# A decoder layer's last stage: four rounding buffers, two clamps on GpSimd, a reordered VectorE and a last store in halves

## The edit

The rounded h has a buffer for each of the four batches, so ScalarE rounds all four ahead of any normalisation. GpSimd clamps batches 1 and 3, VectorE 0 and 2; each batch has a semaphore of its own for TensorE. GpSimd's program has both clamps ahead of the four powers. VectorE takes the residual of batch b + 1 ahead of the shift of batch b. Of the last batch, ScalarE normalises tiles 0 and 1 and VectorE tiles 2 and 3, and the two halves are stored by transfers of their own.

```diff
--- before.py
+++ after.py
@@ -147,7 +147,7 @@
         silu = PT_flat[:, 0:2 * S].rearrange("p (a n) -> p a n", a=2)
         xq_f = PT_flat[:, 2 * S:4 * S].rearrange("p (a n) -> p a n", a=2)
         xq_b = PT_flat[:, 4 * S:5 * S].bitcast(BF16).rearrange("p (a n) -> p a n", a=2)
-        hq_f = PT_flat[:, 5 * S:5 * S + 2 * IC * S].rearrange("p (a c n) -> p a c n", a=2, c=IC)
+        hq_f = PT_flat[:, 5 * S:5 * S + B * IC * S].rearrange("p (a c n) -> p a c n", a=B, c=IC)
 
 
         ring = es.enter_context(nc.psum_tensor("ring", [P, G, 512], F32))
@@ -202,12 +202,13 @@
         xq_ready, xqT_psum, xqT_ready = sem("xq_ready"), sem("xqT_psum"), sem("xqT_ready")
         gscale_ready = sem("gscale_ready")
         gu_psum, silu_ready, h_ready = sem("gu_psum"), sem("silu_ready"), sem("h_ready")
-        hscale_ready, hround, hq_ready = sem("hscale_ready"), sem("hround"), sem("hq_ready")
+        hscale_ready, hround = sem("hscale_ready"), sem("hround")
+        hq_ready = [sem(f"hq_ready{b}") for b in range(B)]
         down_psum = sem("down_psum")
         res3_ready, var3_ready, rstd3_ready, shift3_ready, y_ready, stored = (
             sem("res3_ready"), sem("var3_ready"), sem("rstd3_ready"), sem("shift3_ready"), sem("y_ready"),
             sem("stored"))
-        round_ready = sem("round_ready")
+        round_ready, y_half_ready = sem("round_ready"), sem("y_half_ready")
 
         PREP = 24
         FPREP = 3
@@ -370,10 +371,15 @@
             sp.dma_start(wd_raw[:, :], w_down).then_inc(fw_in, 16)
             guard(2)
             guard(3)
-            for b in range(B):
+            for b in range(B - 1):
                 sp.wait_ge(y_ready, b + 1)
                 sp.dma_start(out[b].rearrange("(t p) d -> p t d", p=P), X[:, b * T:(b + 1) * T, :]).then_inc(stored, 16)
-            sp.wait_ge(stored, 16 * B)
+            rows = out[B - 1].rearrange("(t p) d -> p t d", p=P)
+            sp.wait_ge(y_half_ready, 1)
+            sp.dma_start(rows[:, T // 2:T, :], X[:, NT - T // 2:NT, :]).then_inc(stored, 16)
+            sp.wait_ge(y_ready, B)
+            sp.dma_start(rows[:, 0:T // 2, :], X[:, NT - T:NT - T // 2, :]).then_inc(stored, 16)
+            sp.wait_ge(stored, 16 * (B + 1))
 
         @block.gpsimd
         def _(pool):
@@ -463,13 +469,21 @@
                 elif kind == "stats2":
                     pool.wait_ge(var2_ready, n + 1)
                     pool.tensor_tensor(rstd2[:, :], mv2[:, :, 1], neg_half[:, 0:T], ALU.pow).then_inc(rstd2_ready, 1)
-            for b in range(B):
-
+
+            def last_rstd(b):
                 mv3, rstd3 = ((mv1, rstd1), (mv2, rstd2))[b % 2]
                 pool.wait_ge(var3_ready, b + 1)
                 if b >= 2:
                     pool.wait_ge(y_ready, b - 1)
                 pool.tensor_tensor(rstd3[:, :], mv3[:, :, 1], neg_half[:, 0:T], ALU.pow).then_inc(rstd3_ready, 1)
+
+            for b in (1, 3):
+                hq = HQ[:, :, b * S:(b + 1) * S]
+                pool.wait_ge(hround, b + 1)
+                after(pool.tensor_scalar(hq, hq_f[:, b, :, :], ROUND, QMAX, ALU.subtract, ALU.min))
+                pool.tensor_scalar(hq, hq, -QMAX - 1.0, None, ALU.max).then_inc(hq_ready[b], 1)
+            for b in range(B):
+                last_rstd(b)
 
         @block.scalar
         def _(act):
@@ -574,19 +588,15 @@
 
             def h_steps(b):
 
-                if b >= 2:
-                    act.wait_ge(hq_ready, b - 1)
-                nc.scalar.activation(hq_f[:, b % 2, :, :], HF[:, :, b * S:(b + 1) * S], ACT.Identity,
+                nc.scalar.activation(hq_f[:, b, :, :], HF[:, :, b * S:(b + 1) * S], ACT.Identity,
                                      bias=round_col[:, 0:1], scale=xscale[:, 3:4]).then_inc(hround, 1)
 
-            h_steps(0)
-            h_steps(1)
             for b in range(B):
-
-                if b + 2 < B:
-                    h_steps(b + 2)
+                h_steps(b)
+            for b in range(B):
+
                 act.wait_ge(shift3_ready, b + 1)
-                for t in range(T):
+                for t in range(T if b < B - 1 else T // 2):
                     xt = X[:, b * T + t, :]
                     last = nc.scalar.activation(xt, xt, ACT.Identity, bias=shift3[:, b % 2, t:t + 1],
                                                 scale=(rstd1, rstd2)[b % 2][:, t:t + 1])
@@ -901,16 +911,18 @@
             def h_quant(b):
                 hq = HQ[:, :, b * S:(b + 1) * S]
                 dve.wait_ge(hround, b + 1)
-                after(v.tensor_scalar(hq, hq_f[:, b % 2, :, :], ROUND, QMAX, ALU.subtract, ALU.min))
-                v.tensor_scalar(hq, hq, -QMAX - 1.0, None, ALU.max).then_inc(hq_ready, 1)
-
-            def last_norm(b):
-                mv, stat, rstd = ((mv1, stat1, rstd1), (mv2, stat2, rstd2))[b % 2]
+                after(v.tensor_scalar(hq, hq_f[:, b, :, :], ROUND, QMAX, ALU.subtract, ALU.min))
+                v.tensor_scalar(hq, hq, -QMAX - 1.0, None, ALU.max).then_inc(hq_ready[b], 1)
+
+            def last_residual(b):
                 dve.wait_ge(down_psum, b + 1)
                 y = silu[:, b % 2, :].rearrange("p (t d) -> p t d", t=T)
                 after(v.tensor_tensor(y, banks[:, b % 2, :].rearrange("p (t d) -> p t d", t=T),
                                       out_row[:, :].unsqueeze(1).broadcast_to([P, T, D]), ALU.mult))
                 v.tensor_tensor(tiles(b), tiles(b), y, ALU.add).then_inc(res3_ready, 1)
+
+            def last_variance(b):
+                mv, stat = ((mv1, stat1), (mv2, stat2))[b % 2]
                 dve.wait_ge(res3_ready, b + 1)
                 if b >= 2:
                     dve.wait_ge(shift3_ready, b - 1)
@@ -925,12 +937,15 @@
                                        ALU.mult).then_inc(shift3_ready, 1)
 
             h_quant(0)
-            h_quant(1)
+            h_quant(2)
             for b in range(B):
-                last_norm(b)
-                if b + 2 < B:
-                    h_quant(b + 2)
-                last_shift(b)
+                last_residual(b)
+                if b >= 1:
+                    last_shift(b - 1)
+                last_variance(b)
+            last_shift(B - 1)
+            dve.wait_ge(rstd3_ready, B)
+            normalise(x_views(B - 1)[T // 2:], mv2[:, T // 2:, :], rstd2[:, T // 2:]).then_inc(y_half_ready, 1)
 
         @block.tensor
         def _(pe):
@@ -1153,7 +1168,7 @@
                         x_turn(b + 1)
             scale_of(1)
             for b in range(B):
-                pe.wait_ge(hq_ready, b + 1)
+                pe.wait_ge(hq_ready[b], 1)
                 if b >= 2:
                     pe.wait_ge(res3_ready, b - 1)
                 for t in range(T):
```

## What the kernel has to compute

```python
def _act_fake_quant(x, clip_factor):
    scale = jax.nn.sigmoid(clip_factor) * jnp.max(jnp.abs(x)) / QMAX
    return jnp.clip(_ste_round(x / scale), -QMAX - 1.0, QMAX) * scale
...
    h = _act_fake_quant(jax.nn.silu(gate) * up, clip_down[0])        # 352 columns
    return jnp.einsum('bsi,hi->bsh', h, _weight_fake_quant(w_down))
...
x = _layernorm(x + _L0_ffn_ref(x, ...), axis=-1)
```

## Where the time went without the edit

| what | value |
|---|---|
| time, median of 3 runs | 296.16 us (295.62 to 297.5) |
| the profiled execution's own time | 297.59 us |
| its span in the profile | 295.9 us |
| mean granted TensorE clock | 0.858 of full speed |
| PE busy | 213.8 us (72%) |
| DVE (VectorE) busy | 187.2 us (63%) |
| ACT (ScalarE) busy | 142.5 us (48%) |
| POOL (GpSimd) busy | 103.7 us (35%) |

### One profiled run, no edit

One profiled execution on the slowest core, in us unless ns is written; L12 is line 12 of the kernel. 1 busy time (PEld: TensorE's weight loads), 2 busy tenths in 40 slices (PEclk: granted clock), 3 DMA queues, 4 the chain that ended last, 5 costly groups with the idle time before them and its releaser, 6 DMA issues.

```text
span 295.9 us, 4762 instructions
## 1 busy us (share of the span) xinstructions
PE 213.8 (72%) x1696; PEld 119.8 (41%) x1697; DVE 187.2 (63%) x558; ACT 142.5 (48%) x171; POOL 103.7 (35%) x142
## 2 busy tenths in 40 slices
PE   2596999989999979999997999983666145533110
PEld 1263455444445543534763535652456011113110
DVE  1727534536888859898717257554493668878982
ACT  2064556635676745457676445830133054435432
POOL 6204522385444864245945314440033100000211
PEclk9989999999999999999999799996599655555555
DMA  6900014304000000000000000000000000000112
GB/s 182 298 2 1 2 45 118 97 22 137 4 3 0 2 3 0 2 0 2 1 2 0 2 0 2 0 2 1 0 1 2 0 0 0 0 0 1 35 37 71
DMA packets 12372, 7.99 MB, mean 27 GB/s; under 512 B 696, under 2 KB 11452, under 8 KB 12348
## 3 DMA queue, kind: packets, MB, share of 16 engines
q1 hardware_dynamic: 11096, 6.28, 7.6%
q10 hardware_dynamic: 1252, 1.40, 1.5%
HBM read 5.37 MB, written 2.31 MB: 26 GB/s over the span
## 4 chain that ended last, share of the span: by engine, by line
PE 42%; DVE 26%; ACT 12%; issue 10%; POOL 4%; DMA 3%; ACTq 1%; POOLq 0%; DVEq 0%
PE ring L989 11%; PE avb L1001 6%; ACT PT L494 6%; PE banks L1100 5%; PE banks L1118 4%; DMA wo_sb<-in_L_xattn_Wo_dram 3%; PE banks L957 3%; DVE X L641 3%; DVE ssum L832 2%; ACT PT L497 2%; DVE stat L635 2%; PE banks L1017 2%; DVE spread_qk L891 2%; PE banks L1025 2%; DVE hmaxs L894 2%
## 5 line engine op out<-in xcount | busy, mean ns | idle before, releaser
L494 ACT ACTIVATE PT<-ring 128x2048 f32<-128x2048 f32 x32 | 60.1, 1877 | 39.0 <-PE ring L989 39.0
L989 PE MATMUL ring<-spread_qk 32*128 32x256 f32 (+3 forms) x512 | 48.4, 470 | 6.7 <-ACT PT L494 3.8
L1001 PE MATMUL avb<-PT,v_aug 128*32 128x256 f32 (+3 forms) x512 | 41.7, 441 | 0.7 <-issue 0.7
L989 PEld LDWEIGHTS ring<-spread_qk 32*128 32x128 f32 x512 | 21.9, 184 | 28.4 <-issue 13.8
L431 POOL TENSOR_SCALAR_AFFINE_SELECT PT<-PT 128x512 f32<-128x512 f32 x32 | 20.5, 643 | 29.9 <-ACT PT L494 23.4
L427 POOL TENSOR_SCALAR_AFFINE_SELECT PT<-PT 128x512 f32<-128x512 f32 x32 | 19.9, 645 | 19.6 <-ACT PT L494 19.6
L472 POOL TENSOR_TENSOR rstd<-mv,neg_half 128x4 f32<-128x4 f32 x4 | 4.0, 1007 | 55.2 <-DVE mv L631 55.2
L497 ACT ACTIVATE PT<-ring 128x1024 f32<-128x1024 f32 x16 | 16.4, 1024 | 11.5 <-PE ring L989 11.4
L1001 PEld LDWEIGHTS avb<-PT,v_aug 128*32 128x32 f32 x512 | 12.8, 109 | 18.2 <-issue 13.2
L461 POOL TENSOR_TENSOR s<-s,srec 128x616 f32<-128x616 f32 x12 | 14.6, 1216 | 15.7 <-DVE srec L834 15.6
L1100 PE MATMUL banks<-folded,late 128*128 128x308 f32 x54 | 18.6, 453 | 1.0 <-DVE o_nat L710 0.7
(11 more groups left out here) (165 smaller groups left out, 404.4 us busy)
## 6 DMA issues: line engine op xcount, KB each, us to landing
xT<-in_x_turned_dram SPq DMA_DIRECT2D x4, 256.0 KB, 5.9
X<-in_x_dram SPq DMA_DIRECT2D x4, 256.0 KB, 9.7
folded<-vo_d SPq DMA_DIRECT2D x4, 256.0 KB
out_dram<-X SPq DMA_DIRECT2D x4, 256.0 KB, 2.3
vo_d<-late SPq DMA_DIRECT2D x2, 308.0 KB
vo_d<-s SPq DMA_DIRECT2D x2, 308.0 KB
wk_sb<-in_L_xattn_Wk_dram ACTq DMA_DIRECT2D x1, 256.0 KB, 6.3
wqT<-in_wq_turned_dram ACTq DMA_DIRECT2D x1, 256.0 KB, 7.0
```

Of the source, the lines that this page charges most:

```text
L494: nc.scalar.activation(PT[:, u % NPT, :, 512 * r:512 * r + 512], ring[:, :, :], ACT.Exp).then_inc(probs_ready, 1)
L989: last = pe.matmul(ring[:, i, col:col + S - kt * P], km[32 * i:32 * i + 32, b % 2, j, kt * P:(kt + 1) * P], qm[32 * i:32 * i + 32, b % 2, ...
L1001: last = pe.matmul(avb[32 * i:32 * i + 32, kt * P:S], v_aug[:, b % 2, kt, v0:v0 + 2 * VW], PT[:, u % NPT, i, COL[kt]:COL[kt] + S - kt * P] ...
```

## Forecast, written ahead of the run

VectorE was taken to set the end of the last stage. Savings of 4.8, 1.1 and 0.8 us, less two new waits of 0.7 and 0.3 for the store, gave minus 5.0: 291.2 us, range 290.1 to 293.4.

## Timing with the edit

Slower: a run takes 2.0% more time than it did.

The kernel became slower: 302.12 us, median of 10 runs (300.12 to 304.45), against 296.21 us before, median of 10 runs. The ratio is 1.0203, with a 95% interval of 1.017 to 1.0236. The forecast was 291.2 us, with a range of 290.1 to 293.4, so even its sign was wrong.

The account below looks back on a forecast made before the run.

Parts of the forecast that it names:

- That VectorE sets the end, and that each clamp pair (one batch's two instructions) taken from it is worth 2.4 us: Last stage: VectorE almost never idle until the last variance; two of four clamp pairs taken from it, minus 4.8 us.
- A GpSimd tensor_scalar of 1,536 columns takes 2.0 us: GpSimd's clamps in the last stage: estimated from 512 columns at 0.69 us; four from 268.8 end near 276.9 us.
- The wait for the first root: Last stage: GpSimd's first root, behind both clamp pairs, comes near 278.0 us; VectorE would shift at 277.3: plus 0.7 us.
- The sentence for the other side: GpSimd's clamps at 4.0 us each, first root at 286.0, end at 299.2 us; slower by over 1% had chance 0.05.
- The root of batch 2 hidden under the next residual: Last stage: GpSimd's reciprocal root for batch 2 runs while VectorE does the next residual, saving a wait: minus 1.1 us.
- the last tiles split over two engines: Last batch's normalisation: two tiles on each engine instead of 1.65 us on ScalarE: minus 0.8 us.
- Storing in halves: Kernel's end: last store as two issues on one queue, plus 0.3 us on the 2.7 after the last normalised tile.
- two waits of 0.7 us, for the third rounding and for the first root: Last stage: VectorE waits for batch 2's rounding by ScalarE and for GpSimd's first root, plus 0.7 us each.

## Afterwards

### Why the prediction was wrong

The main cause of the loss is the length of GpSimd's clamp instructions. The prediction put them at 2.0 us each, 8 us for four; they took 5.4 and 4.1 us, 19.3 us in a row. With four instructions of the same shapes and types that multiply and add in their place (which leaves out the limits of -128 and 127), 1.5 us each, the changed kernel took 290.9 us instead of 302.1. With GpSimd's clamps given back to VectorE it took 293.0 us, and with GpSimd's clamps, the four buffers and the early roundings, but nothing else of the change, 307.1 us. The kernel before is at 296.2.

- **That VectorE sets the end, and that each clamp pair (one batch's two instructions) taken from it is worth 2.4 us: right, but not what is left of it.** From all clamps on VectorE to two pairs on GpSimd in the short form, the last stage fell from 27.3 to 24.7 us. That is 2.6 us, of the 4.8 forecast for two pairs: VectorE's other instructions grew by 2.1 us beside GpSimd's, and 2.6 and 2.1 make 4.7.
- **A GpSimd tensor_scalar of 1,536 columns takes 2.0 us: the step that failed.** It was scaled from a row of 512 columns at 0.69 us. That row multiplies and adds, while the clamp subtracts and takes a minimum, then a maximum. With VectorE idle, 1,536 columns took 1.47 us in multiply-and-add form, 5.38 us with subtract and min, 4.09 us with max; 512 columns took 0.62 us in multiply-and-add form and 1.92 with subtract and min. The shape was scaled well enough (too high, if anything); the operation was not asked about. The Trainium skill, in "GPSIMD Engine Reference", section 4.1, Engine selection, has one-input elementwise work of GpSimd at roughly line rate, in a row that names add, mul and max. The multiply-and-add form bears that out (1.47 us, where VectorE's clamp of the same shape takes 1.75); the form with subtract and min (5.38) and the one with max (4.09) do not, and the measurement decides.
- **The wait for the first root was in the sum, at the wrong size.** The root was to come 12.5 us after ScalarE's first rounding; it was ready after 24.3 us (263.92 to 288.19). These 11.8 us, on the stage of 25.4 us that was forecast, give 37.2; measured were 36.1. The sentence for the other side named this way, with clamps of 4.0 us and an end at 299.2 us, and gave slower by over 1% only 0.05. The cost of an operation whose form no row showed carried the whole forecast and deserved far more.
- **VectorE's stalls were missing from the prediction.** A stall here is the extra length of a VectorE instruction beside one of GpSimd's. VectorE's bfloat16 clamp took up to 5.69 us instead of 0.69, its sum of two SBUF tensors 3.58 instead of 0.69 and a step on 4 columns 3.60 instead of 0.17. A clamp from float32 to bfloat16 stayed at 1.73 us and a product that reads PSUM at 0.67. The Trainium skill, "SBUF — State Buffer", section "SBUF: two separate sides", describes an exclusive lock on a port pair that the two engines share, held for a whole instruction by whichever started first, against VectorE's two-port modes and its instructions with two SBUF inputs. The trace agrees as to which instructions stall and that the later one pays: the first stalled clamp ended 0.54 us after GpSimd's instruction (273.17 and 272.63), and where VectorE began first, GpSimd's clamp was the one that grew, from 5.37 to 5.87 us. It does not agree that the lock is always held for the whole instruction: the sum ended 0.76 us before GpSimd's instruction (281.59 and 282.35), and inside a GpSimd piece of 512 columns and 2.00 us a sum that started later ran its usual 0.69 us. There the measurement decides.
- **The stalls are not a second cause beside the length.** With each GpSimd instruction cut into three, they shrank from 12.6 us to under 1 us, and the kernel stayed at 303.0 us: VectorE waited 5.1 us for a product and 8.5 us for the first root instead. Putting that root between the two clamps gave 301.3 us, with the wait moved to the next root. GpSimd's total of about 20 us must pass before the end of the stage, and it shows as a stall, as a wait for a product or as a wait for a root, depending on how it is cut and ordered.
- **The small terms.** The root of batch 2 hidden under the next residual, and the last tiles split over two engines, were worth what was said. Storing in halves was put at plus 0.3 us, a figure that no row gave; the way from ScalarE's last tile to the end fell from 2.7 to 2.3 us instead. The early roundings took away a wait of 0.42 us that was in no term. So the change with all clamps on VectorE gained 3.1 us in the stage (30.4 to 27.3), where the terms forecast gave 1.6 (1.1 and 0.8 less 0.3).
- **The sum was near the mark for short instructions partly by luck.** The stage took 24.7 us with the multiply-and-add form, and the forecast was 25.4. The forecast lacked the 2.1 us of stalls, and had in their place two waits of 0.7 us, for the third rounding and for the first root, that did not come there; the store and the rounding made up for another 1.1 us.

### What to carry to other kernels

Before elementwise work is moved to GpSimd, look for a row of the same operation on that engine, not only of the same shape: subtract and min cost 3.7 times what multiply and add cost here. Even with short instructions, count what they take from the first engine: of 4.8 us moved, 2.6 were gained. Then put the engine's whole queue against the time at which its first result is wanted, with small but urgent work such as a root counted behind it. A VectorE instruction that is many times longer than its twin elsewhere in the trace is probably waiting, though the profile counts it as busy; look for the GpSimd instruction beside it.

### What the runs showed of the hardware that was not expected

- GpSimd's tensor_scalar on 128x1536 takes 5.38 us for subtract and min, 4.09 us for max alone, and 1.47 us for multiply and add, with VectorE idle. Float32 or bfloat16 output made no difference. Which of subtract and min costs was not separated.
- The stall works in both directions and falls on the later instruction: VectorE's bfloat16 clamp waited up to 5.0 us, GpSimd's clamp 0.5 us.
- Not all stalled VectorE instructions ended with GpSimd's. The small variance step ended at 286.55 us, GpSimd's instruction at 286.53; the sum of two SBUF tensors ended at 281.59, 0.76 us before GpSimd's at 282.35. Beside pieces of 512 columns the bfloat16 clamp ended 0.78 us before GpSimd's piece (267.16 and 267.94), and a sum from 270.70 to 271.39 was not stalled by a piece from 269.59 to 271.59. Why these come free earlier was not tested.
